# Attention scores from two f32r parts on two halves of the array rows, stack transfers issued by GpSimd

### What does this kernel compute?

```python
h = _layernorm(x) * (1 + ca) + sa
q, k, v = heads(h @ qkv_w.T + qkv_b)              # 16 heads x 512 tokens x 16
q, k = rope(q), rope(k)
attn = softmax(einsum('bhnd,bhmd->bhnm', q, k) * HD ** -0.5)
x = x + ga * (einsum('bhnm,bhmd->bhnd', attn, v) @ proj_w.T + proj_b)
h = _layernorm(x) * (1 + cb) + sb
y = sum_e combine[e] * ((silu(h @ w_gate[e]) * (h @ w_up[e])) @ w_down[e])   # 16 experts
x = x + gb * (y + shared(h))
```

### What was edited?

Q and K have two parts each, high and low, both f32r (fp32 words that TensorE multiplies in one pass). Three products of parts are kept, 48 rows, and a 49th for the maximum, which is one f32r row in place of two bf16 rows. The stacks hold heads 0 to 7 on partitions 0 to 48 and heads 8 to 15 on partitions 64 to 112. A pair of score tiles is now heads h and h+8, one matmul on each half of the array rows, and the products with V and the rows of the projection's weights follow that order. In the exponential slots the scores are issued and released by pairs. Each part needs one ScalarE copy and one GpSimd subtraction less; the high part is written as soon as ScalarE has made it. GpSimd, in place of SyncE, issues the reads into the stacks and the moves of the maxima's rows. The split of the maxima into two bf16 parts on DVE is gone. The modulation weights, loaded once, are staged elsewhere.

```diff
-Q_PART = (0, 0, 1, 1, 0, 2)
-K_PART = (0, 1, 0, 1, 2, 0)
+HI, LO = 0, 1
+Q_PART = (HI, HI, LO)
+K_PART = (HI, LO, HI)
...
-        qs = sb("qs", [P, H, N], BF16)
-        ks = sb("ks", [P, H, N], BF16)
+        qs = sb("qs", [P, HP, N], F32R)
+        ks = sb("ks", [P, HP, N], F32R)
...
-        part_rows = nc.dram_tensor("part_rows", [2, 3, HD, H, N], BF16, kind="Internal").ap()
+        part_rows = nc.dram_tensor("part_rows", [2, 2, HD, H, N], F32R, kind="Internal").ap()
...
+            def write_part(n, t, a):
+
+                if a == HI and later(n):
+                    sp.wait_ge(s_stk, 16 * STACK_DMAS * n)
+                    sp.nop(nofuse=True)
                 for r in range(2):
...
+                    sp.wait_ge((s_pa, s_pp)[a], PART_STEPS * n + 2 * t + r + 1)
+                    dst = part_rows[t, a, r * HALF:(r + 1) * HALF, :, :].rearrange("d h n -> (d h) n").bitcast(F32)
+                    sp.dma_start(dst, part[t][a][r]).then_inc(s_prow[t][a], 16)
...
                     if e == TAIL and not last:
-                        write_parts(b + 1, 0)
+                        write_part(b + 1, 0, HI)
+                        write_part(b + 1, 0, LO)
                     if e == TAIL + 1 and not last:
-                        stack(b + 1, 0)
-                        write_parts(b + 1, 1)
-                    if e == TAIL + 2 and not last:
-                        stack(b + 1, 1)
+                        write_part(b + 1, 1, HI)
+                        write_part(b + 1, 1, LO)
...
+            def remainder(n, t, r):
+
+                pool.wait_ge(s_pa, PART_STEPS * n + 2 * t + r + 1)
+                pool.tensor_tensor(part[t][LO][r].bitcast(F32R), part[t][LO][r], part[t][HI][r],
+                                   ALU.subtract).then_inc(s_pp, 1)
+
+            def stack(n, t, a):
+
+                pool.wait_ge(s_prow[t][a], 32 * n + 32)
+                pool.nop(nofuse=True)
+                for g in range(GROUPS):
+                    if (Q_PART, K_PART)[t][g] == a:
+                        for side in range(2):
+                            row = side * SIDE + g * HD
+                            src = part_rows[t, a, :, side * HP:(side + 1) * HP, :].rearrange("d h n -> d (h n)")
+                            dst = (qs, ks)[t][row:row + HD, :, :].rearrange("d h n -> d (h n)")
+                            pool.dma_start(dst, src).then_inc(s_stk, 16)
...
+                    pool.dma_start(dst, mT[16 * side:16 * side + 16, half, :]).then_inc(s_mrow[half], 16)
...
+                    if e in (TAIL + 1, TAIL + 2) and not last:
+                        for a in range(2):
+                            stack(b + 1, e - TAIL - 1, a)
...
-                    for j in range(2):
-                        h, q = divmod(2 * k + j, TT)
-                        mm = pe.matmul(banks[j], qs[0:ROWS, h, q * P:(q + 1) * P], ks[0:ROWS, h, :],
+                    hp, q = divmod(k, TT)
+                    for side in range(2):
+                        rows = slice(side * SIDE, side * SIDE + ROWS)
+                        mm = pe.matmul(banks[side], qs[rows, hp, q * P:(q + 1) * P], ks[rows, hp, :],
                                        start=True, stop=True)
...
-                for j in range(4):
-                    s, h = 4 * g + j, 4 * quad + j
-                    if s >= 3:
-                        pe.wait_ge(s_ex, TILES * b + s - 2)
-                    elif s == 2:
+                for i in range(2):
+                    hp = 2 * quad + i
+                    if g == 0 and i == 1:
                         pe.wait_ge(s_rd, ring_dve * (b + 1) - 1)
-                    pe.matmul(S[s % 3], ks[0:ROWS + SHIFT_ROWS, h, kt * P:(kt + 1) * P],
-                              qs[0:ROWS + SHIFT_ROWS, h, :], start=True, stop=True).then_inc(s_st, 1)
-                    if g and j == 2:
+                    if g or i:
+                        pe.wait_ge(s_ex, TILES * b + 4 * g + 2 * i - 1)
+                    for side in range(2):
+                        rows = slice(side * SIDE, side * SIDE + ROWS + 1)
+                        mm = pe.matmul(S[(4 * g + 2 * i + side) % 3], ks[rows, hp, kt * P:(kt + 1) * P],
+                                       qs[rows, hp, :], start=True, stop=True)
+                    mm.then_inc(s_st, 2)
+                    if g and i == 0:
                         times_v(b, g - 1)
```

More of the change, by code:

```diff
@@ L55 @@
 SENTINEL = -3.0e38
-Q_PART = (0, 0, 1, 1, 0, 2)
-K_PART = (0, 1, 0, 1, 2, 0)
+HI, LO = 0, 1
+Q_PART = (HI, HI, LO)
+K_PART = (HI, LO, HI)
 GROUPS = len(Q_PART)
 ROWS = GROUPS * HD
-SHIFT_ROWS = 2
+SIDE = P // 2
+HP = H // 2
 SA, CA, GA, GPB, SB, CB, GB = range(0, 14, 2)
@@ L74 @@
 ROPE_STEPS = 12
-PART_STEPS = 8
+PART_STEPS = 4
 NORM_AT = (0, 3, 7, 10)
@@ L78 @@
 RT_STEPS = 32
-STACK_DMAS = 2 * GROUPS
+STACK_DMAS = 2 * 2 * GROUPS
 SHARED = SLOTS - E
@@ L113, in build @@
         ident = sb("ident", [P, P])
-        ident_b = sb("ident_b", [P, P], BF16)
         gk_s = sb("gk_s", [P, CT, E])
@@ L146, in build @@
         mx = sb("mx", [P, TILES])
-        m12 = sb("m12", [P, 2, 2, 32], BF16)
-        mT = sb("mT", [32, 2, 2, P], BF16)
+        mT = sb("mT", [32, 2, P], F32R)
         st1, st2 = sb("st1", [P, TT, 6]), sb("st2", [P, TT, 6])
@@ L164, in build @@
         O = S[3]
-        wmod_v = qs[:, :, :].rearrange("p h n -> p (h n)").bitcast(F32)[:, 0:CT * 6 * C] \
-            .rearrange("p (c n) -> p c n", c=CT)
+        wmod_at = [(on[:, :, :].rearrange("p q n -> p (q n)"), 0, 4), (cb[:, :, :].rearrange("p q n -> p (q n)"), 4, 6),
+                   (both[:, :], 10, 2)]
+        wmod_v = [(v.rearrange("p (c n) -> p c n", c=CT), k, n) for v, k, n in wmod_at]
         ptf = pt[:, :, :, :].rearrange("p a b n -> p (a b) n")
@@ L171, in build @@
             .rearrange("p (c n) -> p c n", c=CT)
-        parts = [ptf[:, 3 * t:3 * t + 3, :].rearrange("p a n -> p (a n)").bitcast(BF16)
-                 .rearrange("p (j r n) -> p j r n", j=3, r=2) for t in range(2)]
+        part = [[[ptf[:, 4 * t + 2 * a + r, :] for r in range(2)] for a in range(2)] for t in range(2)]
+        mx_of = mx[:, :].rearrange("p (f j k) -> p f k j", f=2, j=2)
         tiles_b = [ptf[:, i:i + FOLDED, :].rearrange("p a n -> p (a n)").bitcast(BF16)
                    .rearrange("p (j n) -> p j n", n=N) for i in (0, 8 - FOLDED)]
-        rope_a, rope_b = (ptf[:, 6, :], ptf[:, 7, :]), nrm[:, :]
+        rope_b = nrm[:, :]
         v_heads = [v_s[:, t, 0:H * VW].rearrange("p (h d) -> p h d", h=H) for t in range(TT)]
@@ L235, in build @@
         s_pp = sem("s_pp")
-        s_prow = [sem("s_prow0"), sem("s_prow1")]
+        s_prow = [[sem(f"s_prow{t}{a}") for a in range(2)] for t in range(2)]
         s_stk = sem("s_stk")
@@ L241, in build @@
         s_fo = sem("s_fo")
-        s_mm = sem("s_mm")
         s_mrow = [sem("s_mrow0"), sem("s_mrow1")]
@@ L312, in maxima_of @@
             return own + [("fold", e - 1)] * (e - 1 in folded)
[L315 to L320, removed]
+        own_of_half = [max(nth[ring_at[("pair", k)]] for k in range((half + 1) * PAIRS // 2)
+                           if not by_act[ring_at[("pair", k)]]) for half in range(2)]
+        folds_of_half = [sum(pairs[-1][1] < (half + 1) * PAIRS // 2 for pairs in folded.values())
+                         for half in range(2)]
         groups_of = {}
@@ L343, in load_cb @@
                 sp.dma_start(cb[:, x % 3, :], cd[x, :].partition_broadcast(P)).then_inc(s_cb[x % 3], 16)
[L345 to L352, removed]
-                for r in range(2):
[L355 to L370, removed]
+            def write_part(n, t, a):
+                if a == HI and later(n):
+                    sp.wait_ge(s_stk, 16 * STACK_DMAS * n)
+                    sp.nop(nofuse=True)
+                for r in range(2):
+                    sp.wait_ge((s_pa, s_pp)[a], PART_STEPS * n + 2 * t + r + 1)
+                    dst = part_rows[t, a, r * HALF:(r + 1) * HALF, :, :].rearrange("d h n -> (d h) n").bitcast(F32)
+                    sp.dma_start(dst, part[t][a][r]).then_inc(s_prow[t][a], 16)
             def load_x_ln(b, first):
@@ L421, in iteration @@
                 for e in range(0 if first else 1, SLOTS):
[L422 to L425, removed]
                     if first:
@@ L452, in _ @@
             sp.dma_start(xa[:, :, :], x_t[0]).then_inc(s_xln, 16)
-            sp.dma_start(wmod_v, wmod.rearrange("(c p) n -> p c n", p=P)).then_inc(s_wmod, 16)
+            for v, k, n in wmod_v:
+                sp.dma_start(v, wmod[:, k * P:(k + n) * P].rearrange("(c p) n -> p c n", p=P)).then_inc(s_wmod, 16)
             for dst, src in ((ident[:, :], ident_in), (cos_s[:, :], cosT), (sin_s[:, :], sinT),
@@ L461, in _ @@
             sp.dma_start(wqkv_v, wqkv.rearrange("(c p) n -> p c n", p=P)).then_inc(s_wq, 16)
[L462 to L465, removed]
+            for t in range(2):
+                for a in range(2):
+                    write_part(0, t, a)
             iteration(0, first=True)
```

(120 more changed lines are left out.)

### What does the profiler show before the change?

The page is one execution under the profiler, slowest core; times in us unless marked ns, Lnnn a source line. Parts: engine busy times, 40 slices in busy tenths (PEclk is TensorE's granted clock), DMA queues, the critical chain, the costliest instruction groups (busy, mean ns, idle before and its releaser), DMA issues.

```text
span 2647.5 us, 39130 instructions
## 1 busy us (share of the span) xinstructions
PE 2373.3 (90%) x10992; PEld 1122.0 (42%) x10992; DVE 1568.4 (59%) x2970; ACT 1441.8 (54%) x2326; POOL 966.7 (37%) x776
## 2 busy tenths in 40 slices
PE   4576989989898998989999898998989899898998
PEld 3123344444444444344444434444443444444444
DVE  4445566574756657465665656666575665747442
ACT  0554636556563655646465564646656365565632
POOL 1333243433434343243433324343332434334245
PEclk8598999999999999999999999999999999999999
DMA  4433151331615133151522415142151513315111
GB/s 107 96 80 89 37 103 49 77 81 44 112 36 96 57 68 90 35 120 31 93 65 58 101 34 112 40 87 73 44 112 37 108 44 76 81 41 107 39 50 48
DMA packets 104981, 189.22 MB, mean 71 GB/s; under 512 B 14064, under 2 KB 63472, under 8 KB 101744
## 3 DMA queue, kind: packets, MB, share of 16 engines
q1 hardware_dynamic: 104816, 187.73, 31.6%
HBM read 144.69 MB, written 34.08 MB: 68 GB/s over the span
## 4 chain that ended last, share of the span: by engine, by line
PE 38%; issue 23%; DVE 13%; POOL 10%; DMA 10%; ACT 4%; SPq 2%; POOLq 0%; DVEq 0%; ACTq 0%
PE S L821 7%; PE S L807 7%; DVE pt L1050 6%; POOL ff L488 4%; DMA part_rows<-pt 4%; DMA ks<-part_rows 3%; PE S L783 3%; POOL pt L504 2%; PE G L728 2%; PE G L726 2%; POOL in_lo L495 2%; PE G L727 2%; DVE ff L1013 2%; PE Y L726 2%; PE Y L728 2%
## 5 line engine op out<-in xcount | busy, mean ns | idle before, releaser
L495 POOL TENSOR_TENSOR in_lo<-ff,in_hi 128x512 fp32r<-128x512 f32 x288 | 376.3, 1307 | 879.8 <-ACT in_hi L576 879.8
L598 ACT ACTIVATE pt<-S 128x512 f32<-128x512 f32 x1024 | 546.6, 600 | 163.9 <-PE S L807 149.1
L1013 DVE SCALAR_TENSOR_TENSOR ff<-ff,G 128x512 f32<-128x512 f32 x288 | 196.9, 684 | 529.9 <-ACT ff L570 511.7
L488 POOL TENSOR_TENSOR ff<-ff,cb 128x512 f32<-128x512 f32 x256 | 328.5, 1283 | 440.1 <-DVE ff L1013 440.1
L587 ACT ACTIVATE pt<-S 128x1024 bf16<-128x1024 f32 x384 | 391.6, 1021 | 175.6 <-PE S L783 118.4
L783 PE MATMUL S<-ks,qs 96*128 96x512 bf16 x1024 | 312.3, 405 | 105.3 <-DMA ks<-part_rows 74.9
L726 PE MATMUL G<-h_hi,wgu_hi 128*128 128x512 f32 x576 | 338.9, 588 | 31.8 <-DVE h_lo L1133 31.8
L726 PE MATMUL U<-h_hi,wgu_hi 128*128 128x512 f32 x576 | 349.4, 607 | 4.7 <-DVE ff L1019 4.7
L726 PE MATMUL Y<-in_hi,wd_hi 128*128 128x512 f32 x576 | 335.6, 583 | 3.1 <-POOL in_lo L495 3.1
L807 PE MATMUL S<-qs,ks 98*128 98x512 bf16 x1024 | 311.2, 384 | 15.3 <-ACT pt L598 14.0
L1050 DVE TENSOR_TENSOR pt<-pt 128x2048 bf16<-128x2048 bf16 (+3 forms) x384 | 314.9, 820 | 9.9
(11 more groups left out here) (141 smaller groups left out, 3129.1 us busy)
## 6 DMA issues: line engine op xcount, KB each, us to landing
cb<-combine_rows SPq DMA_DIRECT2D x256, 256.0 KB, 3.2
part_rows<-pt SPq DMA_DIRECT2D x64, 384.0 KB, 5.8
qs<-part_rows SPq DMA_DIRECT2D x96, 256.0 KB, 9.9
ks<-part_rows SPq DMA_DIRECT2D x96, 256.0 KB, 8.8
xa<-x SPq DMA_DIRECT2D x32, 512.0 KB, 4.5
x<-xa SPq DMA_DIRECT2D x16, 512.0 KB, 2.9
out<-x SPq DMA_DIRECT2D x16, 512.0 KB, 4.7
x<-wffn SPq DMA_DIRECT2D x9, 384.0 KB, 3.6
```

The costliest lines, as they stand in the source:

```text
L488: pool.tensor_tensor(ff[:, e % 2, :], ff[:, e % 2, :], cb[:, x % 3, :], ALU.mult).then_inc(s_fp, 1)
L495: pool.tensor_tensor(in_lo[:, e % 2, :], ff[:, e % 2, :], in_hi[:, e % 2, :].bitcast(F32), ALU.subtract).then_inc(s_fp, 1)
L598: act.activation(pt[:, g % 2, j, :], S[s % 3], ACT.Exp, scale=SM_SCALE).then_inc(s_ex, 1)
L1013: dve.scalar_tensor_tensor(ff[:, e % 2, :], ff[:, e % 2, :], 1.0, G[:, :], ALU.add, ALU.mult).then_inc(s_fd, 1)
```

### How long did it take before?

| | before |
|---|---|
| median of 3 runs | 2657.19 us (2651.19 to 2657.81) |
| profiled execution | 2649.37 us, span 2647.5 us |
| TensorE matmul busy (PE) | 2373.3 us (90%), 10992 instructions |
| VectorE (DVE) | 1568.4 us (59%) |
| ScalarE (ACT) | 1441.8 us (54%) |
| GpSimd (POOL) | 966.7 us (37%) |
| moved by DMA | 189.22 MB |

### What was expected?

TensorE's score products were taken to mostly set the two score stretches, with ScalarE waiting. Gains of about 70 us there and about 25 us at the hand-over led to 2,562 us, between 2,480 and 2,670.

### What happened to the run time?

Change in run time: +2.7%.

The changed kernel takes 2728.7 us (median of 4 runs, 2716.92 to 2733.05) against 2654.5 us for the kernel before on the same chip: a ratio of 1.0273, 95% interval 1.0237 to 1.0309. It is 74 us slower, where 2,562 us and a gain were forecast.

A forecast was written before the change was run, and what follows sets the result against it.

The forecast's parts named there:

- the two stretches with score products: Maxima and exponentials: cheaper pairs free 8 to 12 us of TensorE per batch; 4.5 counted, about 70 us in all.
- the hand-over: Change to the next batch: four of eight remainders go, a copy and a remainder leave; 1.5 us per batch, about 25.
- the way to slower: GpSimd, held in order behind writes and transfer issue, delays the expert pipeline some 8 us per batch: about 2,700 us; slower 0.16.
- the price of a pair: Score products on TensorE: two heads on the array's halves cost 0.25 to 0.30 us, against about 0.43 us before.
- The first half of the argument: Score pairs on TensorE: if both halves of the array rows stream together, a pair costs little over one product.
- The second half: Score pairs on TensorE: the f32r weight load occupies at most some 0.13 us, judged from the V projection's products.

The follow-up runs named there:

- a_sp: The changed kernel with SyncE again issuing the stack reads and the moves of the maxima's rows: 2654.23 us, ratio 0.9990 to the kernel before.
- a_pad_bf16: The changed kernel with 72 TensorE instructions more ahead of the loop and score products on bf16 views of the stacks: 2612.96 us, ratio 0.9827.

### Why was the prediction wrong?

The kernel was forecast to get faster, by about 70 us in the two stretches with score products (the maxima and the exponentials) and 25 us at the hand-over (from the first Q product of the next batch to its first score product, which waits for the K stack). It got 74 us slower.

The main cause of the 74 us is that TensorE's loop was fetched again. At 8 of the loop's 13 branches back to its start a new fetch of the program followed, nine packets each time on TensorE's instruction queue (89 in the run instead of 17). The branch instruction took 4.0 to 6.1 us there and 0.2 us elsewhere, and TensorE stood idle for 6.2 to 8.5 us, most of it after the K stack had landed. With 72 harmless instructions ahead of the loop the fetch went back to 17 packets and the time from 2728.7 to 2672.6 us: 56 us. The trace prices it the same: 8 batches of 164.2 us against 157.5 us for four others, 8 x 6.7 = 54 us. The prediction had no term for the program's own code, and the profile of the kernel before gave no hint of it. The fetch and the wait stand side by side in the trace: around the branch at 1192.1 us q8's packets start at 1191.9, 1193.1 and 1196.9 us, the branch instruction takes 4.03 us, and TensorE is idle for 6.22 us.

What makes it happen is narrowed, not settled. Undoing either of two things took it away: GpSimd's issue of the transfers (with SyncE's, TensorE's program being the same, 17 packets), and the place of the loop (72 instructions more, 17 packets). Something of the new products or parts seems to be needed as well: the kernel before with GpSimd's issue showed 17 packets, and 18 with its loop moved to nearly the place of the changed one, but in one profiled execution each. How an issue on GpSimd reaches TensorE's fetch was not shown. The moment of the branch does not decide it alone: it comes 48.7 us after the first Q product in the changed kernel and 48.6 us with the 72 instructions.

The second cause is the issue on GpSimd itself. It stood in the prediction as the way to slower, through a GpSimd held in order, at 8 us per batch. The traces fit that mechanism; its size was about seven times too large. In the kernel before, with only the issue moved, it cost 16 us (2673.4 against 2657.6 us); between the changed kernel with GpSimd's issue (and the 72 instructions) and with SyncE's, with no code fetched again in either, 18 us, about 1.1 us per batch. The traces show why it is small: six transfers hold GpSimd for 3 us, twice per batch, and TensorE reaches the loop's end 3.1 us later (48.7 against 45.6 us after the first Q product), but the stack lands at about 50 us in both, so most of that falls into a wait that was there anyway. What is left shows mostly in the maxima (50.2 against 49.1 us per batch). How much of it belongs to the twelve stack transfers and how much to the four small moves of the maxima's rows, which hold GpSimd for 0.5 us each, was not separated.

The step that failed in the forecast of the gain is the price of a pair, two score tiles on the two halves of the array rows. The prediction put it at 0.25 to 0.30 us and counted 70 us for the two stretches. The first half of the argument held: the two halves of the array stream together, 3 ns apart, and a pair right behind a pair costs 0.23 us. The second half did not. The weight load was bounded by 0.13 us from the V projection, where loads are hidden behind products of the same shape; the load's own rows there read 0.19 to 0.20 us. In the order of this kernel nearly every pair stands alone between products of other shapes, and its own load is not hidden there: 0.43 us for the pair. Nor is the load of a full-array product behind it: 0.43 instead of 0.24 us. Two bf16 products took 0.43 to 0.44 us, and the product behind them 0.23. In the usual order of four tiles among the exponentials, from end to end, three tiles, the first V product, the fourth tile and the expert product behind it took 0.65 + 0.55 + 0.32 + 0.23 = 1.75 us before; two pairs, the first V product and the expert product took 0.43 + 0.55 + 0.43 + 0.43 = 1.84 us after. At 16 such groups per batch that is an estimate of 1.4 us, and the stretch of exponentials went from 55.2 to 56.6 us. With bf16 views of the same words, whose load takes 0.093 us instead of 0.188, the lone pair fell to 0.33 us, the stretch to 53.9 us and the kernel by 60 us, to 2613 us: what held the pair was its load. Not every f32r load of 0.19 us stands in the open: for a full-array load behind a full-array product, and for a pair right behind a pair, the products end 0.23 to 0.24 us apart, against 0.43 us for a half-array load behind a full-array product. What in TensorE makes the difference was not shown.

What was right is the hand-over. Two stages less for each part and an earlier write of the high part were counted as 1.5 us per batch; with SyncE's issue the stretch fell from 52.2 to 49.8 us, 2.4 us. With that issue the new products, parts and transfers together give 2654.2 us, ratio 0.9990 (0.9976 to 1.0004) to the kernel before: nothing measurable is left. In the two profiled executions the 14 looped batches gain 11 us (hand-over 34 less, exponentials 20 more, maxima 3 more) and the start up to the first score product gains 6 us; the first batch (157.0 against 150.1 us) and the last batch with the end lose 7 us each.

So of the 74 us, 56 go with the second fetch and 18 with the issue by GpSimd; without both, the changed kernel takes as long as the kernel before, because what the hand-over gained went into the exponentials, the first batch and the end.

### What carries over to other kernels?

In this kernel, packing small-row products on the two halves of the array gained only where pairs came back to back: a pair right behind a pair cost 0.23 us, a lone pair among full-array products 0.43 us, and the full-array product behind the lone pair 0.43 instead of 0.23 us. So count the neighbours, and try the narrower type. Here bf16 on both sides saved 0.10 us at the lone pair, as much as its load became shorter (0.188 to 0.093 us), and nothing at the product behind it. When a long loop gets slower at its branch for no released reason ("issue" in the waits), compare the time of the branch instruction (here 4.0 to 6.1 us against 0.2 us) and the packets of the instruction queues (here 89 against 17) in the two profiles first: a few instructions ahead of the loop are a cheap test (here 72 of them, and 56 us less). Before moving the issue of transfers to an engine that computes in order on the path, see how long that engine is held per transfer (here GpSimd for 0.5 us each), and what already waits there.

### What did the runs show of the hardware that was not expected?

- With TensorE's program untouched by the edit (10,960 weight loads in both profiles), its loop was fetched again at 8 branches where GpSimd issued the stacks (the changed kernel: 89 packets on q8) and at none where SyncE issued the same transfers (run a_sp: 17 packets, no branch over 0.24 us).
- Each second fetch of the changed kernel was nine packets of 16,384 bytes, spread over the batch (at the branch of 864.7 us they start at 865.2, 865.7, 870.8, 880.3, 902.0, 931.9, 952.9, 972.3 and 1001.4 us). It came and went, as the branch instruction's time shows: 0.24, 0.22 and 0.22 us at 392.8, 550.7 and 706.9 us; 4.0 to 5.4 us at the six branches from 864.7 to 1684.1 us; 0.23 us at 1847.4, 6.1 at 2005.9, 0.23 at 2171.2 and 5.0 at 2329.1 us. The last branch, at 2492.7 us, does not go back and took 0.08 us.
- In the changed kernel a half-array weight load of f32r (0.188 us) was not hidden behind a full-array product (0.43 us from its end to the pair's end), though a full-array load of the same length was (0.23 to 0.24 us from end to end, L724 behind L723). The half-array load in bf16 takes 0.093 us (run a_pad_bf16), and the pair ends 0.33 us behind the full-array product.
- A full-array product behind a half-array pair ended 0.43 us after it whether the pair was f32r (changed kernel, L723 at 1268.72 us) or bf16 (run a_pad_bf16, L723 at 1054.80 us). Behind a bf16 score of 98 rows it ended 0.23 us after it (kernel before, L726 at 1074.70 us).
